# The ends of the chunks beside the next fronts, and the channel mix inside the next scan, in a four-layer kernel

**Trace summary.** The page is one execution under the profiler, slowest core; times in us unless marked ns, Lnnn a source line. Parts: engine busy times, 40 slices in busy tenths (PEclk is TensorE's granted clock), DMA queues, the critical chain, the costliest instruction groups (busy, mean ns, idle before and its releaser), DMA issues. The chain is left out here.

```text
span 3510.0 us, 64431 instructions
## 1 busy us (share of the span) xinstructions
PE 2906.9 (83%) x18753; PEld 1519.5 (43%) x18753; DVE 2009.1 (57%) x4196; ACT 1397.8 (40%) x3007; POOL 633.6 (18%) x482
## 2 busy tenths in 40 slices
PE   5899999999999999996766756699999978766775
PEld 3344444444444444442333333366666545333342
DVE  3667676767677676773646646244444420546644
ACT  2255555555555555654121121344444432121121
POOL 5222211222211222210312312000000000312321
PEclk8799999999999999998978878799999989978887
DMA  6333333333333333331000000111111000100000
GB/s 197 99 101 113 84 99 113 113 101 113 96 88 113 113 107 107 107 71 47 13 0 0 0 0 0 58 32 31 30 27 31 26 27 9 47 0 0 0 0 21
DMA packets 117129, 204.92 MB, mean 58 GB/s; under 512 B 39681, under 2 KB 84462, under 8 KB 116462
## 3 DMA queue, kind: packets, MB, share of 16 engines
q1 hardware_dynamic: 116846, 201.08, 20.0%
HBM read 156.09 MB, written 44.59 MB: 57 GB/s over the span
## 5 line engine op out<-in xcount | busy, mean ns | idle before, releaser
L589 DVE CUSTOM_DVE_ANT_0 masked<-ps_a,mask 112x750 f32<-112x750 f32 x1024 | 941.9, 937 | 377.4 <-PE ps_a L476 368.6
L549 ACT ACTIVATE probs<-ps_a 128x448 f32<-128x448 f32 (+1 forms) x1536 | 743.3, 542 | 547.2 <-PE ps_a L442 543.2
L476 PE MATMUL ps_a<-ks,q_row 96*112 96x375 bf16 x2048 | 529.4, 341 | 57.9 <-DVE part_max L589 35.6
L442 PE MATMUL ps_a<-q_sc,ks 99*128 99x448 bf16 (+1 forms) x1536 | 449.9, 359 | 50.4 <-ACT probs L549 28.6
L462 PE MATMUL ps_a<-probs,vp 128*32 128x224 f32 x6144 | 379.3, 365 | 1.2 <-ACT probs L549 0.9
L476 PEld LDWEIGHTS ps_a<-ks,q_row 96*112 96x112 bf16 x2048 | 219.7, 132 | 329.7 <-issue 269.7
L1868 DVE CUSTOM_DVE_ANT_0 f_masked<-ps_c,f_mp 112x432 f32<-112x432 f32 x256 | 145.6, 606 | 225.2 <-PE ps_c L1720 222.8
L442 PEld LDWEIGHTS ps_a<-q_sc,ks 99*128 99x128 bf16 (+1 forms) x1536 | 132.3, 100 | 282.5 <-issue 233.7
L239 POOL CAST k_piece<-kv_t 64x1500 bf16<-64x1500 f32 x32 | 45.6, 1426 | 1042.1 <-ACT kv_t L231 1041.8
L462 PEld LDWEIGHTS ps_a<-probs,vp 128*32 128x32 f32 x6144 | 164.2, 110 | 160.4 <-ACT probs L549 59.4
L218 PE MATMUL ps_a<-ctx_t,wkv 128*128 128x375 f32 x512 | 198.6, 514 | 20.1 <-DVE x_nat L350 10.8
(11 more groups left out here) (283 smaller groups left out, 3909.3 us busy)
## 6 DMA issues: line engine op xcount, KB each, us to landing
ctx_t<-in_ctx_t SPq DMA_DIRECT2D x32, 1500.0 KB, 8.9
ks<-k_scr SPq DMA_DIRECT2D x64, 562.5 KB, 5.1
mask<-in_mask SPq DMA_DIRECT2D x64, 328.1 KB, 5.3
k_scr<-k_piece SPq DMA_DIRECT2D x64, 281.2 KB, 6.5
k_scr<-k_piece SPq DMA_DIRECT2D x64, 187.5 KB, 6.8
f_context<-in_ctx_t SPq DMA_DIRECT2D x32, 375.0 KB, 3.1
k_scr<-k_piece SPq DMA_DIRECT2D x64, 93.8 KB, 7.0
q_row<-q_scr SPq DMA_DIRECT2D x64, 84.0 KB, 4.5
```

The source lines that it names most:

```text
L442: mm = pe.matmul(out, ks[par][:, j, at], q_sc[par][:, j], start=True, stop=not with_mask)
L476: mm = pe.matmul(ps[0:2 * L, bank + i, 0:SC], q_row[which][:, j, h, gp * 2 * L:(gp + 1) * 2 * L], ks[which][0:SROWS, j, at], start=True, s ...
L549: act.activation(probs[t % 2][0:n, i], ps[0:n, k % SCORE_BANKS, 0:PW] .rearrange("p (h n) -> p h n", h=2), ACT.Exp).then_inc(probs_done, 1)
L589: dve.tensor_tensor_reduce(out=masked[:, u % 2], in0=two_banks(bank, 2 * L), in1=in_two(mask[which][:, c * SU:(c + 1) * SU]), scale=1.0, s ...
```

**Starting point.**

- median of 3 runs: 3510.84 us (3501.47 to 3511.61)
- the profiled execution: 3511.76 us, its span 3510.0 us
- TensorE matmul busy: 2906.9 us (83%)
- VectorE busy: 2009.1 us (57%)
- ScalarE busy: 1397.8 us (40%)
- GpSimd busy: 633.6 us (18%)
- granted TensorE clock, mean: 0.915 of 2.4 GHz

**Task.**

```
xa = _ln(x, ln1_w, ln1_b)
sx = jnp.concatenate([state[:, 1:2] - xa[:, :1], xa[:, :-1] - xa[:, 1:]], axis=1)
xxx = jnp.tanh((xa + sx * maa_x) @ maa_w1).reshape(b, l, 5, DM)
xxx = jnp.einsum('blfd,fde->blfe', xxx, maa_w2)
xm = xa[:, :, None] + sx[:, :, None] * (maa_stack + xxx)
...
w = jnp.exp(-jnp.exp(time_decay + jnp.tanh(xw @ td_w1) @ td_w2)).reshape(b, l, h, s_)
...
def step(s, rkvw):
    a = k_t[..., :, None] * v_t[..., None, :]
    out = jnp.einsum('bhi,bhij->bhj', r_t, u * a + s)
    s = a + w_t[..., :, None] * s
...
x1 = x + og * g @ Wo.T
xc = _ln(x1, ln2_w, ln2_b)
...
rr = jax.nn.sigmoid(xr2 @ Wfr.T)
kk = jnp.square(jax.nn.relu(xk2 @ Wfk.T))
return x1 + rr * (kk @ Wfv.T)
```

**Change tried.** The loops are gone: every engine's program for the four chunks is written out. A lap c from -1 to 3 holds the scan and the end of chunk c and the front of chunk c + 1.

- In the scan of chunk c, VectorE's `ahead(c + 1, step)` does the next chunk's norms, token shift and `xx` after given steps, and TensorE turns the next rows after `vb` 12 (`XT_AT`).
- After the scan, the order is that of `TOGETHER` on TensorE, and a hand-written alternation on the others.
- The products `fk`, `fr` and `fv` of chunk c - 1 come after `vb` 1, 4 and 7 of chunk c (`TAIL`), GpSimd's squares after its second `rs`, VectorE's `add_ffn` after step 10. The last chunk's follow its end, as before.
- The second norm has its own tiles (`xhat2`, `xn2`, `sx2`, and a second set of the small ones).

```
+TAIL = {1: "fk", 4: "fr", 7: "fv"}
+TOGETHER = (("lora", 1, 2), ("var", 0, 2), ("mix", 1, 4), ("dec1", 1, 1), ("mix", 1, 2), ("dec2", 1, 2), ("key", 1, 2),
+            ("mix", 1, 2), ("att", 0, 2), ("val", 1, 2), ("mix", 1, 2), ("rec", 1, 2), ("xt2", 0, 2), ("gate", 1, 2),
+            ("fk", 0, 2), ("fr", 0, 2), ("fv", 0, 2))
...
+            for i in range(KC * HS):
+                out.append(("vb", i, c))
+                if c >= 1 and i in TAIL:
+                    out += [(TAIL[i], k, c - 1) for k in range(KC)]
+                if i == HS + 1:
+                    out.append(("bonus", 0, c))
+                if ahead and i == xt_at:
+                    out += [("xt", k, n) for k in range(KC)]
...
+                for c in range(-1, CHUNKS_R):
+                    n = c + 1
+                    now, more = c >= 0, n < CHUNKS_R
...
+                    if more:
+                        decay(n)
+                        if c >= 0:
+                            act.wait_ge(used["bonus"], 2 * (c + 1))
+                        copies(n, "val", vt)
+                    if now:
+                        deviation(c, 2, 0)
+                    if more:
+                        if c >= 0:
+                            act.wait_ge(s["rs"], 16 * (c + 1))
+                        copies(n, "rec", rt)
...
+                    steps = {1: "stat0", 3: "norm0", 4: "gain0", 5: "bias0", 7: "stat1", 9: "norm1", 14: "shift",
+                             15: "lora"} if after_layer0 else {7: "stat1", 9: "norm1", 14: "shift", 15: "lora"}
...
+                        if c + 1 < CHUNKS_R:
+                            ahead(c + 1, i)
+                        if c >= 1 and i == 10:
+                            add_ffn(c - 1)
...
+                        if m == 2 and c >= 1:
+                            squares(c - 1)
```

More of the change, by code:

```diff
@@ L809, in rwkv @@
         s = {n: sem(n) for n in names}
-        order = product_order()
-        bank = {}
-        before = {}
-        last = {}
-        for lap in range(2):
-            n = 0
-            for unit in order:
-                b = n % 6
-                n += 1
-                before[unit] = (last.get(b), lap)
-                bank[unit] = b
-                last[b] = (unit, lap)
+        XT_AT = 12
+        order = product_order(XT_AT)
+        bank, before = {}, {}
+        for n, unit in enumerate(order):
+            bank[unit] = n % 6
+            before[unit] = order[n - 6] if n >= 6 else None
         Y_BANKS = (6, 7)
@@ L968, in sum_state @@
                     mm.then_inc(s["summed"], 1)
-                chunk(0)
-                with laps(nc, pe, 1, B // CB) as c:
-                    chunk(c)
+                products()
             @block.scalar
@@ L1023, in chunk @@
-                    for k in range(KC):
-                        read("fk", c, k, relu[:, k], ACT.Relu).then_inc(used["fk"], 1)
-                    for i in range(2):
-                        read("fr", c, i, r_th[:, i], ACT.Tanh, ps[:, bank["fr", i], :], scale=0.5)\
-                            .then_inc(used["fr"], 1)
-                with laps(nc, act, 0, B // CB) as c:
-                    chunk(c)
+                             by_batch(ps[:, bank["key", k, c], 0:N])).then_inc(used["key"], 1)
@@ L1114, in chunk, with scan @@
+                def scan(c):
                     dve.wait_ge(s["dec_w"], 2 * (c + 1))
@@ L1156, in chunk, with gates, toward_ffn @@
+                def gates(c):
+                    for k in range(KC):
+                        dve.wait_ge(made["gate"], 2 * c + k + 1)
+                        dve.wait_ge(s["g_th"], 2 * c + k + 1)
+                        dve.scalar_tensor_tensor(gt[:, k], g_th[:, k], 1.0, ps[:, bank["gate", k, c], 0:N],
+                                                 ALU.add, ALU.mult).then_inc(used["gate"], 1)
+                def toward_ffn(c):
                     token_shift(c, 0, "sx2a", "sx2b")
@@ L1166, in chunk @@
-                    for i in range(2):
-                        dve.wait_ge(used["fv"], 2 * c + i + 1)
-                        two = x_nat[:, bass.ds(c * CP + 2 * i, 2), :]
-                        dve.scalar_tensor_tensor(two, rv[:, i].rearrange("p (g e) -> p g e", g=2), 0.5, two,
-                                                 ALU.mult, ALU.add).then_inc(s["x2"], 1)
-                    dve.wait_ge(s["x2"], 2 * (c + 1))
-                with laps(nc, dve, 0, B // CB) as c:
-                    chunk(c)
+                for c in range(-1, CHUNKS_R):
+                    n = c + 1
+                    now, more = c >= 0, n < CHUNKS_R
+                    if now:
+                        scan(c)
+                        deviations(c)
+                    else:
+                        for step in range(KC * HS):
+                            ahead(n, step)
+                    if more:
+                        part_of(n, 0)
+                    if now:
+                        group_inverse(c, 0)
+                    if more:
+                        part_of(n, 1)
+                    if now:
+                        group_norm(c, 0)
+                        group_inverse(c, 1)
+                    if more:
+                        part_of(n, 2)
+                    if now:
+                        group_norm(c, 1)
+                    if more:
+                        part_of(n, 3)
+                    if now:
+                        add_attention(c)
+                        spread(c, 2)
+                    if more:
+                        part_of(n, 4)
+                    if now:
+                        normalize(c, 2, xhat2, "xhat2")
+                    if more:
+                        bonus_rows(n)
+                    if now:
+                        toward_ffn(c)
+                    if more:
+                        gates(n)
+                    if now and not more:
+                        add_ffn(c)
@@ L1198, in chunk @@
                         pool.tensor_tensor(rs[:, m % 4], rt[:, m // HS], state[:, m % 3], ALU.mult).then_inc(s["rs"], 1)
-                    for k in range(KC):
-                        pool.wait_ge(used["fk"], 2 * c + k + 1)
-                        pool.tensor_tensor(kk[:, k, 0:N], relu[:, k], relu[:, k], ALU.mult).then_inc(s["kk"], 1)
-                with laps(nc, pool, 0, B // CB) as c:
-                    chunk(c)
+                for c in range(-1, CHUNKS_R):
+                    if c >= 0:
+                        read_outs(c)
+                    if c + 1 < CHUNKS_R:
+                        mixes(c + 1)
+                squares(CHUNKS_R - 1)
         clear(nc, sems)
```

341 lines of the change are left out of this document (192 added, 149 removed).

**After the run.** Change in run time: -5.7%.

The changed kernel takes 3310.22 us (median of four runs, 3304.51 to 3311.26), the kernel before in the same comparison 3509.7. The ratio is 0.9433, with a 95% interval from 0.9414 to 0.9451: 5.7% faster. The forecast was 3315. The span fell by 201.4 us, from 3510.0 to 3308.6, and the mean granted clock rose from 0.915 to 0.936. From the first statistics of a layer to its last addition to x, layer b took 534.2 and now takes 431.3; layer d took 510.4 and now 418.2: 195.0 us less together, where the forecast had 196.5. Its granted clock goes along, 0.946 in the longest and 0.960 in the shortest.

What follows compares the result with a forecast made beforehand. Scans were taken as bound by VectorE, the stretches between them by engines waiting for each other. From 3511.8 us, -283.3 + 56.9 + 16.5 + 18.6 + 4.8 - 8 - 2 = -196.5 gave 3315, range 3265 to 3385.

Steps and rivals of the forecast that it cites:

- The stretch: From a scan's last `yo` to the next `kv`: walked engine by engine to 44.1 us, six together 283.3 us less.
- GpSimd's interference: Between scans: GpSimd's five mixes hold up VectorE's operations with two inputs, 0 to 4 us a stretch, taken as 2.0.
- The low clock: Between scans: `lora` products may run at TensorE's low clock, 0 to 3.5 us a stretch with what follows, taken as 3.0.
- The scans: All scans pay for work moved into them: 56.9 + 16.5 + 18.6 + 4.8 - 8, together 88.8 us more.
- the term of 8 less: In the scans: added VectorE work beside GpSimd shortens scan operations from 1.72 to 1.09, between 0 and 23 us, taken as 8.
- The stalls up to the ninth row: In scans, VectorE waits for TensorE's ninth `vb`: 3.7 in two of d, 5.6 in each layer's last, 18.6 us.
- the bank of `bonus`: In scan step 13 a product waits for the bank VectorE frees in step 12: 0.8 in six scans, 4.8 us.
- The table loads: On ScalarE between scans: each load counted at 1.28 us without drain; by the skill's figure 16 us more, for 3333.
- TensorE at the low clock: Rival: TensorE stays at the low clock, a stretch takes some 68 us and scans grow; 3725 us, chance 3%.
- The queues one after the other: Rival: front and end between scans serialise behind ScalarE's second square root, stretch 60 us; 3411 us, chance 12%.
- The sign of being wrong: Between scans: VectorE idle for over 5 us in a new stretch would show the forecast wrong.
- GpSimd holds VectorE everywhere: Rival: stretch 46.6 us, no scan shorter, 27 added two-input operations pay 0.63 each; 3355 us, chance 18%.

Runs made afterwards that it cites:

- half of the mixes: Changed kernel with GpSimd adding only the first half of the columns of every mix, the other half left zero: 3288.1 us, ratio 0.9369.
- the group norm first: Changed kernel with VectorE's second and third mix pairs behind the group norm's operations: 3294.58 us, ratio 0.9384.
- the runs without the one and without the other: Two runs from the changed kernel: channel mix back at its own chunk's end, 3344.42 us; next chunk's front behind the scan, 3356.85 us.
- the last experiment: Kernel with the second normalising early, and in layer d alone the next front's steps and the channel mix's add earlier in the scans: 3284.31 us, ratio 0.9352.

**Why the prediction was right, step by step.**

**The stretch, 44.1 forecast, 43.0 to 44.1 measured.** The number was right, two of its terms were not. *GpSimd's interference* was put at 2.0 between 0 and 4; in the first stretch L1230 loses twice 1.64 against the 0.51 that it takes free of GpSimd, and L1092 1.81 against 0.16, 5.1 together. I had scaled it from the scan operation, 0.63 beside a partner of 1.13, and had read there that GpSimd's product starts inside the slow scan operation. It does not: in the earlier trace rows it starts at 1729.62, 0.35 ahead of the scan operation at 1729.97, and has 0.78 left. What the rows show instead is that an operation is held until GpSimd's is done, so that it loses about what is left of its partner when it starts: 1.64 of 1.90 left (1771.97 to 1773.87), 1.81 of 1.96, 0.97 of 1.11 with gain and bias on ScalarE, 0.63 of 0.78 in the scan before. Where less is left, the scan operation loses less, as in d's second scan, with 0.59 left:

```profile
3029.47 1.14 POOL L1343 TENSOR_TENSOR d_rs<-d_rt,d_state 128x448 f32<-128x448 f32 x1 [3.32 <-DVE d_state L1203]
3030.02 1.53 DVE L1203 TENSOR_TENSOR_SCAN d_state<-d_w,d_kv 128x448 f32<-128x448 f32 x1
```

In both cases the scan operation ends 0.94 after GpSimd's product. I counted a middle value and did not look on the walk which operation would start beside which mix. *The low clock* was put at 3.0: in d's first stretch `mean` takes 3.19 instead of 1.90 (granted clock 0.50) and `lora` 3.91 instead of 3.17, 2.0; in the first of b `lora` is at 3.17, its full speed, and the output product takes 5.41 instead of 3.72, 1.7 (granted clock 0.68 there; in the five other stretches it takes 3.7). The walk itself was about 2 too long: the turned rows come back 2.1 after the normalising, not 2.85, and the output product starts at 19.2 without the holds, not at 20.1. The experiments bear out a larger term than 2.0, but not every hold is paid in full: half of the mixes gave 3.35 a stretch, the group norm first 2.0 for 3.3 of holds, and with the second normalising early it is 3.9 for 4.0 of holds (5.1 less the 1.07 that the token shift now loses).

**The scans, +88.8 forecast, +89.7 measured.** Here too errors cancel. VectorE's busy time in the scans rose by 54.0 (334.7 against 280.7); the forecast had 56.9 + 16.5 - 8 = 65.4. The scan operations alone take 169.1 instead of 205.2, 36 less, and 68 of 128 are under 1.2 us instead of 24: the term of 8 less, with bounds of 0 and 23, was far too small. The prediction reckoned the gain only at the added places; 64 of the 128 scan operations now meet no GpSimd operation, where 16 did, and some others start later beside it. But the work put in takes 90 instead of 73, partly as it is held itself (1.12 us for the small operation at 3031.65); by the runs without the one and without the other, the excess is the front's, 72 instead of 57. The idle time rose by 35.6 (65.8 against 30.1), where the forecast had 18.6 + 4.8. The stalls up to the ninth row are right: 4.3 in each of two scans of d (3.7) and 6.0 in the two last scans (5.6), 20.5 in sum. What was forecast for the rest, 4.8, is too small. In the first scan of each layer, which has no channel mix, it is the bank of `bonus`, as forecast, but VectorE waits 1.62 for it instead of 0.8, and up to 1.76 for the next row. TensorE's timeline in d's first scan:

```profile
2947.23 0.59 PE L929 MATMUL ps_d<-d_s,d_ident 128*128 128x8 f32 x2 [5.26 <-DVE d_cv L1166]
```

In the scans with a channel mix it is mostly another bank: TensorE waits 3.70 for `rv`, which frees the bank of `fv` (the row at 3036.36), and does the next rows at the low clock (1.81 for a pair that takes 0.98, granted clock 0.50). With the addition a step earlier, and the front's steps moved with it, the wait of 1.71 is gone in the last experiment.

**The table loads.** Counted at 1.28 without a drain; right, by the rows and by the run with two more. The prediction's estimate by the Trainium skill's figure is added up wrongly: 3315 and 16 are 3331, not 3333, 21 above the measured time. Its 9.8 for the scan operations is a slip too: fifteen places at 0.63 are 9.5.

**The rivals.** TensorE at the low clock: the granted clock is 0.96 to 0.98 in the stretches and 0.83 to 0.92 in the scans, so it did not come. The queues one after the other: VectorE's longest wait in the first stretch is the one before its first mix, 4.64, which was on the walk; all others are under 2. The sign of being wrong, VectorE idle for over 5 us in a new stretch, is met by no single wait; the sum of its waits there is 11.6 of 43.8. GpSimd holds VectorE everywhere: true in the stretch, as far as operations that can be held meet a mix, and true of some added operations in the scan; what it missed is that the scan operation gains more than they lose. The Trainium skill's *GPSIMD Engine Reference*, Specifications, names VectorE operations with two SBUF inputs or in a 2-port mode; the rows agree with it (held: the scan operation, the token shift, `og`, the small `shift`; not held: the reciprocals and the additions that read PSUM), and it gives no size. That gain and bias, with one tile as input, are held would need the 2-port mode, which no row shows.

**A faster version.** With the group norm ahead of the second mix pair and the second normalising early, the kernel takes 3285.64, 0.9351 of the kernel before against 0.9433 for the change alone.

**What to carry to other kernels.**

Where no engine is full and all wait in turn, walk the new order once with the durations of the trace, engine by engine, and put a wait where the walk has one; the sum of stretches and scans came out within 2 us of 195, in part by errors that cancelled. Before a GpSimd operation is laid beside VectorE, look which of VectorE's operations would start beside it: put a reciprocal or a read of PSUM there, not a small operation on the path. When two terms are uncertain in opposite directions, a right sum says nothing of either; only runs that move one of them do.

**What was unexpected.**

An operation of VectorE on 128 x 4 numbers, 0.16 us alone, took 1.97 beside a GpSimd addition of 2.08 and 1.02 beside one of 1.13: it is held to the other's end, whatever its own size. Taking the held operation away moved the hold to the next one (0.62 to 1.59). And work put into the scan made the scan operations faster by 36 us, since half of them no longer start beside GpSimd's product. Two more table loads delayed TensorE's products by some 2 us a stretch, and in four stretches of six products at a lower granted clock cost another 1.7 on top.
